# Centred residual rows in the last score bank, block maxima over pairs for the weights, the second feed-forward bank one group later

### What is the reference?

```python
x = x + attention(layernorm(x), W_Q, W_K, W_V)
x = x + ffn(layernorm(x), w_gate, w_up, w_down)

# attention: rotary q and k with a position scale, then
scores = q @ k.T
p = softmax(scores) * 0.9 ** abs(n - m)        # decay after the softmax
return p @ v

# ffn (256 -> 704 -> 256), every operand of a product quantised in blocks of 16:
scale = maximum(max(abs(block)) / 6, 1e-12)
q = nearest of (0, .5, 1, 1.5, 2, 3, 4, 6) to abs(block / scale), signed, * scale
h = silu(xq @ gate_q.T) * (xq @ up_q.T)
return hq @ down_q.T
```

### What does the change do?

The centred residual rows (`xc`) and their block maxima (`xam`) are placed in score bank 3 instead of `xv` and a buffer; ScalarE no longer waits for the tile before to be quantised, and TensorE waits ahead of bank 3 for the scaling that reads `xc`. The second hT transpose moves one group later in TensorE's order, with the slots numbered as before. The clamp of the weights' block maxima is a maximum over pairs with a constant, and the multiplication by a sixth moves to ScalarE. At the start the identity loads first and TensorE does 30 and 12 more transposes of it (`WARM`).

```diff
@@ -43,6 +43,7 @@
 RING = 3
 XR, LAG, LATER = 8, 5, 3
 W_SLOTS = 3
+WARM = (30, 12)
 W_FROM, W_CHUNKS = 2, 10
 V_SPLIT = (10, 12, 14, 0, 1, 3, 5, 7)
 V_LOAD = (8, 9, 12, 14, 15, 1, 3, 5)
@@ -98,9 +99,9 @@
                 take("xqT", s - 2)
             if g + 2 < len(gs):
                 take("pT", s - 1, g + 2)
-            if g == max(len(gs) - LATER, 0) and has(s - LAG):
-                take("hT", s - LAG, 0)
-                take("hT", s - LAG, 1)
+            for h in range(2):
+                if g == min(max(len(gs) - LATER, 0) + h, max(len(gs), 1) - 1) and has(s - LAG):
+                    take("hT", s - LAG, h)
         if has(s - 2):
             for p in range(len(PIECES)):
                 take("gu", s - 2, p)
@@ -147,8 +148,8 @@
 
         gate_in, down_in = sb("gate_in", [P, WC]), sb("down_in", [P, WC])
         w_stage, w_exp = [gate_in[:, :], hq_buf[:, 0:WC], down_in[:, :]], h_buf[0][:, :]
-        wam, wrs = xv[:, 0:WB], xe[:, 0:WB]
-        ws = [xq[:, 0:WB], xq[:, P:P + WB], xv[:, P:P + WB]]
+        wam, wrs = xv[:, 0:2 * WB].rearrange("p (b a) -> p b a", a=2), xe[:, 0:WB]
+        ws = [xq[:, 0:WB], xq[:, P:P + WB], xe[:, P:P + WB]]
         st1, mv1, var1, rstd1 = sb("st1", [P, CT, 6]), *([sb(f"{n}{i}", w) for i in range(2)] for n, w in (("mv1", [P, CT, 3]), ("var1", [P, CT]), ("rstd1", [P, CT])))
         st2, mv2, var2, rstd2, rstd6 = sb("st2", [P, 6]), sb("mv2", [P, 2]), sb("var2", [P, 1]), sb("rstd2", [P, 1]), sb("rstd6", [P, 1])
         aggr_pad = sb("aggr_pad", [P, 1])
@@ -157,7 +158,7 @@
         psum_row = sb("psum_row", [P, 2, 2])
         zero, exp_ready = sb("zero", [P, 1]), sb("exp_ready", [P, 1])
         rsum, rinv = sb("rsum", [P, 2]), sb("rinv", [P, 1])
-        xam, xs, xrs = (sb(n, [P, XB]) for n in ("xam", "xs", "xrs"))
+        xs, xrs = (sb(n, [P, XB]) for n in ("xs", "xrs"))
         ham, hrs, hs = sb("ham", [P, HB]), sb("hrs", [P, HB]), [sb(f"hs{i}", [P, HB]) for i in range(2)]
 
 
@@ -190,6 +191,8 @@
         score = ctx.enter_context(nc.psum_tensor("score", [P, 4, CH], F32))
         ring = [ctx.enter_context(nc.psum_tensor(f"ring{i}", [P, CH], F32)) for i in range(RING)]
         acc = ctx.enter_context(nc.psum_tensor("acc", [P, 2, D], F32))
+
+        xc, xam = score[:, 3, 0:D], score[:, 3, D:D + XB]
         pv_out, dn_out = acc[:, 0, :], acc[:, 1, :]
         t_bank = [ring[0], ring[1]]
         v_bank = [ring[2][:, :].rearrange("p (t d) -> p t d", t=2), acc[:, :, :]]
@@ -197,7 +200,7 @@
         ident_in, decay_in, wqkv_in = sem("ident_in"), sem("decay_in"), [sem(f"w_{n}_in") for n in ("q", "k", "v")]
         w_loaded = [sem(f"w_{n}_loaded") for n in ("gate", "up", "down")]
         constants_set, eps_set, wqkv_hi, wqkv_lo = sem("constants_set"), sem("eps_set"), sem("wqkv_hi"), sem("wqkv_lo")
-        w_step, w_rounded, w_levelled, w_quant = sem("w_step"), sem("w_rounded"), sem("w_levelled"), sem("w_quant")
+        w_step, w_scaled, w_rounded, w_levelled, w_quant = sem("w_step"), sem("w_scaled"), sem("w_rounded"), sem("w_levelled"), sem("w_quant")
         x_loaded = [sem(f"x_loaded{i}") for i in range(2)]
         tab_loaded = [sem(f"tab_loaded{i}") for i in range(NC)]
         ln1_stat, ln1_var, ln1_rstd, centred, xn_ready = sem("ln1_stat"), sem("ln1_var"), sem("ln1_rstd"), sem("centred"), sem("xn_ready")
@@ -343,11 +346,11 @@
                 src = q_dram[bass.ds(j + t // T if more else j, 1), t % T // CT, :, :, t % CT * P:(t % CT + 1) * P]
                 sp.dma_start(q_raw[t % 2][:], src.rearrange("o p k n -> p (o k) n")).then_inc(q_back[t % 2], 16)
 
+            sp.dma_start(ident[:], eye).then_inc(ident_in, 16)
             chunk_x(0, 1, 0, False)
             for i, w in ((1, WK), (0, WQ), (2, WV)):
                 sp.dma_start(w_raw[:, i * KT * D:(i + 1) * KT * D].rearrange("p (k n) -> p k n", k=KT),
                              w.rearrange("(k p) n -> p k n", p=P)).then_inc(wqkv_in[i], 16)
-            sp.dma_start(ident[:], eye).then_inc(ident_in, 16)
             chunk_x(0, 1, 1, False)
             chunk_tab(0)
             chunk_x(0, 1, 2)
@@ -498,8 +501,15 @@
                                      lambda m, k: w_in[m][:, k, 2 * D:3 * D], range(KT))
                     mm.then_inc(v_filled, 1)
 
+            def warm(n):
+
+                for i in range(n):
+                    pe.transpose(ring[2][:, 0:P], ident[:], ident[:])
+
             pe.wait_ge(ident_in, 16)
+            warm(WARM[0])
             chunk_x(0, 0)
+            warm(WARM[1])
             for i in range(B):
                 for c in range(NC):
                     chunk(i, c, ahead(i, c, 1))
@@ -525,6 +535,8 @@
                             pe.wait_ge(rotated, 2 * NCH - 1 + o // 2 + PRIME)
                     elif o == 0:
                         pe.wait_ge(exped, 2 * g)
+                    if o == 3 and has(at, s - 2):
+                        pe.wait_ge(xq_step, (tile(at, s - 2) + 1) * NSTEP_XQ - 2)
                     mm = product(score[:, o, :], lambda a, k: q_st[s % 2][:, a, k, :],
                                  lambda m, k: keys[m][:, k, o * CH:(o + 1) * CH], range(KT))
                     if o % 2:
@@ -564,7 +576,8 @@
             def attend(at, t, meanwhile, later):
                 if not has(at, t):
                     meanwhile()
-                    later()
+                    later(0)
+                    later(1)
                     return
                 gs = groups(t % T)
                 edges = edges_at(at, t)
@@ -593,13 +606,15 @@
                         meanwhile()
                     if g + 2 < len(gs):
                         group(at, t, g + 2)
-                    if g == max(len(gs) - LATER, 0):
-                        later()
-
-            def h_transposed(at, t):
-                if has(at, t):
-                    pe.wait_ge(hq_ready, tile(at, t) + 1)
-                    for h, ks in enumerate((range(0, CT), range(CT, HK))):
+                    for h in range(2):
+                        if g == min(max(len(gs) - LATER, 0) + h, len(gs) - 1):
+                            later(h)
+
+            def h_transposed(at, t, h):
+                if has(at, t):
+                    for ks in (range(0, CT), range(CT, HK))[h:h + 1]:
+                        if h == 0:
+                            pe.wait_ge(hq_ready, tile(at, t) + 1)
                         dst = slot(at, "hT", t, h)
                         for j, k in enumerate(ks):
                             mm = pe.transpose(dst[:, j * P:(j + 1) * P], hq[t % 2][:, k * P:(k + 1) * P], ident[:])
@@ -636,7 +651,7 @@
                     pe.wait_ge(v_split, 2 * NC)
                 for i in ((range(4), range(4, 9))[s] if at[2] is first_plan and s < 2 else ()):
                     weights(at, i)
-                attend(at, s - 1, lambda: x_transposed(at, s - 2), lambda: h_transposed(at, s - LAG))
+                attend(at, s - 1, lambda: x_transposed(at, s - 2), lambda h: h_transposed(at, s - LAG, h))
                 gate_up(at, s - 2)
                 down(at, s - LAG)
 
@@ -701,6 +716,13 @@
                 else:
                     chunk_v(i, c)
 
+            def weights_scaled(u):
+
+                n, part = divmod(u - W_FROM, W_CHUNKS)
+                if 0 <= n < 3 and part == 2:
+                    act.wait_ge(w_step, n * NSTEP_W + 2)
+                    act.activation(ws[n], wrs, ACT.Copy, scale=SIXTH).then_inc(w_scaled, 1)
+
             def queries(at, s):
 
                 g = tile(at, s)
@@ -715,6 +737,7 @@
                 for c in range(NC):
                     if i == B - 1 and c == NC - 1:
                         queries(first, 0)
+                    weights_scaled(i * NC + c)
                     chunk(i, c)
 
 
@@ -762,9 +785,7 @@
                 if has(at, t):
                     g = tile(at, t)
                     act.wait_ge(ln2_mean, g + 1)
-                    if has(at, t - 1):
-                        act.wait_ge(xq_ready, g)
-                    act.activation(xv[:], x_res[:, t % XR, :], ACT.Identity, bias=mv2[:, 0:1], scale=-1.0).then_inc(x_centred, 1)
+                    act.activation(xc, x_res[:, t % XR, :], ACT.Identity, bias=mv2[:, 0:1], scale=-1.0).then_inc(x_centred, 1)
 
             def gate(at, t, meanwhile):
                 if not has(at, t):
@@ -976,12 +997,6 @@
 
                 return then, wait, lambda: n[0]
 
-            def scales(then, wait, am, s, rs):
-
-                then(dve.tensor_scalar(s, am, SIXTH, 1e-12, ALU.mult, ALU.max))
-                wait()
-                then(dve.reciprocal(rs, s))
-
             def exponent(then, v, e):
                 then(dve.tensor_scalar(e.bitcast(I32), v.bitcast(I32), EXPONENT, None, ALU.bitwise_and))
 
@@ -1052,20 +1067,23 @@
                 n, part = divmod(u - W_FROM, W_CHUNKS)
                 if not 0 <= n < 3 or part > 5:
                     return
-                then, wait, count = chain(w_step, n * NSTEP_W + (0, 1, 3, 4, 5, 6)[part])
```

(30 more changed lines are left out.)

### What did one profiled run look like?

How to read it: one execution, slowest core, us unless ns; L and a number is a source line. 1 busy time by engine, 2 the same in 40 slices (tenths; PEclk the granted TensorE clock), 3 DMA queues, 4 the chain that set the end, 5 groups by cost and what they waited for, 6 DMA issues and landing times.

```text
span 2644.8 us, 51900 instructions
## 1 busy us (share of the span) xinstructions
PE 2578.5 (97%) x16146; PEld 2310.8 (87%) x16146; DVE 2151.9 (81%) x4784; ACT 1516.3 (57%) x2966; POOL 1851.8 (70%) x1919
## 2 busy tenths in 40 slices
PE   8999999999999999999999999999999999999997
PEld 7888878988998889988998889888998899888987
DVE  8999878878888788878888788878887888878886
ACT  5666555556565555556555555555555555555554
POOL 6999947666766666767766676666676776667665
PEclk9999999999999999999999999999999999999999
DMA  7777510121111311121112111131113111211110
GB/s 278 282 282 271 192 35 29 33 91 56 39 37 41 105 35 41 38 98 41 41 33 90 58 39 37 41 105 33 43 35 99 42 41 33 87 60 39 37 37 21
DMA packets 163479, 203.37 MB, mean 77 GB/s; under 512 B 15184, under 2 KB 116752, under 8 KB 163216
## 3 DMA queue, kind: packets, MB, share of 16 engines
q1 hardware_dynamic: 163216, 200.01, 23.2%
HBM read 103.42 MB, written 77.59 MB: 68 GB/s over the span
## 4 chain that ended last, share of the span: by engine, by line
PE 80%; DVE 4%; issue 1%; ACT 1%; POOL 1%; DVEq 0%; POOLq 0%
PE score L463 26%; PE ring L463 18%; PE acc L587 18%; PE acc L463 9%; PE ring L556 5%; PE ring L605 3%; DVE smax L1137 2%; DVE xqT L1124 1%; PE acc L627 1%; PE ring L547 1%; ACT xqT L723 0%; DVE nmax L1140 0%; POOL h_buf L932 0%; DVE hT L1124 0%; POOL h_buf L926 0%
## 5 line engine op out<-in xcount | busy, mean ns | idle before, releaser
L463 PE MATMUL score<-keys,q_st 128*128 128x512 f32 x3072 | 773.2, 401 | 18.0 <-issue 11.9
L463 PEld LDWEIGHTS score<-keys,q_st 128*128 128x128 f32 x3072 | 562.8, 190 | 135.7 <-issue 16.9
L911 POOL TENSOR_TENSOR probs<-probs,decay 128x512 f32<-128x512 f32 (+3 forms) x416 | 454.4, 1105 | 179.3 <-ACT probs L753 179.3
L587 PE MATMUL acc<-vals,pT 128*128 128x256 f32 x3984 | 534.4, 285 | 1.6 <-DVE pT L1124 1.6
L1137 DVE TENSOR_REDUCE smax<-score 128x1 f32<-128x1024 f32 x256 | 313.4, 1224 | 245.8 <-PE score L463 244.2
L463 PE MATMUL ring<-w_gu,xqT 128*128 128x512 f32 (+1 forms) x2304 | 509.2, 375 | 0.0
L587 PEld LDWEIGHTS acc<-vals,pT 128*128 128x128 f32 x3984 | 494.6, 189 | 8.1 <-DVE pT L1124 3.3
L723 ACT ACTIVATE pT<-ring 128x512 fp32r<-128x512 f32 (+3 forms) x432 | 226.4, 534 | 453.0 <-PE ring L556 445.4
L463 PEld LDWEIGHTS ring<-w_gu,xqT 128*128 128x128 f32 x2304 | 419.3, 188 | 62.6
L1124 DVE TENSOR_TENSOR pT<-ring,pT 128x512 fp32r<-128x512 f32 (+3 forms) x432 | 250.9, 606 | 68.9 <-ACT pT L723 67.8
L917 POOL TENSOR_TENSOR xv<-xv,xe 128x256 f32<-128x256 f32 x128 | 93.8, 733 | 277.1 <-DVE xv L993 277.1
(11 more groups left out here) (128 smaller groups left out, 4544.7 us busy)
## 6 DMA issues: line engine op xcount, KB each, us to landing
k_dram<-keys SPq DMA_DIRECT2D x56, 512.0 KB, 4.6
keys<-k_dram SPq DMA_DIRECT2D x56, 512.0 KB, 7.5
edge<-vals SPq DMA_DIRECT2D x288, 64.0 KB, 2.0
q_raw<-q_dram SPq DMA_DIRECT2D x129, 128.0 KB, 2.6
x_in<-X SPq DMA_DIRECT2D x32, 512.0 KB, 4.5
q_dram<-q_stage SPq DMA_DIRECT2D x32, 512.0 KB, 5.6
x_res<-X SPq DMA_DIRECT2D x128, 128.0 KB, 2.0
out<-x_res SPq DMA_DIRECT2D x128, 128.0 KB, 1.7
```

What stands on the lines that cost most here:

```text
L463: mm = pe.matmul(dst, stat(a, k), mov(m, k), start=i == 0, stop=ends and i == n - 1)
L587: mm = pe.matmul(pv_out, pT[g % 2][:, a, j * P:(j + 1) * P], edge[place][:] if kb in edges else vals[m][:, kb, :], start=i == 0, stop=i == ...
L911: op = pool.tensor_tensor(probs[:, k0:k1], probs[:, k0:k1], decay[:, off + k0:off + k1], ALU.mult)
```

### How long did it take before?

| what | value |
|---|---|
| median of the runs | 2640.75 us |
| profiled execution, its own time | 2646.61 us |
| profiled execution, span | 2644.8 us, granted clock 0.995 |
| PE (matmul) busy | 2578.5 us, 97% |
| VectorE busy | 2151.9 us, 81% |
| GpSimd busy | 1851.8 us, 70% |
| ScalarE busy | 1516.3 us, 57% |
| chain that ended last | PE 80%, DVE 4%, ACT 1%, POOL 1%, issue 1% |
| products with the values, L587 | 3984, 534.4 us (0.134 us each) |
| PE idle before L605, for VectorE's xqT L1124 | 13.3 us, 38 times |
| PE idle before the scores, for issue | 11.9 us, 6 times |
| PE idle before the first transposes, L472 | 10.6 us, once |

### What was expected?

TensorE was taken as the bound; 2640.75 us less 23 for the second hT transpose's wait and 2 for the opening gave 2615.7 us, range 2602 to 2632, with 0.87 for faster by over 0.2%.

### Faster or slower?

Run time went down by 1.6%.

The changed kernel takes 2599.98 us (median of 4 runs, 2599.13 to 2602.3) against 2641.32 us (2639.51 to 2645.39): ratio 0.9843, 95% interval 0.9826 to 0.986. The profiled execution took 2602.3 us, its span is 2597.8 us, 47.0 us under that of before, whose profiled execution (2646.61 us) was slower than its median.

What follows compares the result with a forecast made beforehand.

Steps and rivals of the forecast that it cites:

- What bounds the kernel, and which wait goes: TensorE, busy 97% of the span; in three-group steps the second hT transpose waits until VectorE has emptied the xqT bank.
- The size of that term: Second hT wait: some 80 of 128 steps lose about 0.33 us, 26 us in all; 23 us taken as gained.
- a row with 0.28 us and one with 0.66 us: Profile examples of the second hT wait, giving the range lost in a three-group step; with four groups nothing.
- upper bound: Idle time before the hT transposes, 47.0 us over 114 waits, less 0.11 us each: 34 us; lower bound 13.3 us.
- The sum: 2640.75 us less 23 for the hT order and 2 for the opening: 2615.7 us.
- Nothing of the score bank or the clamp lies on the path: Wait for centred rows in score bank 3 ends some 4 us before TensorE comes there; neither it nor the clamp gains.
- The later exponentials are taken in by slack: ScalarE's exponentials start up to 1.6 us later; VectorE's idle 1.24 us and GpSimd's slack absorb it; otherwise about 2680 us.
- The opening gives 2 us: At the start, added transposes run while TensorE idles: 2.5 us back on first projection products, 0.5 us lost to identity's load.
- the 2.5 us that the prediction expected back: Part of the first twelve projection products' 5.49 us, against 3.01 us for later twelve, expected back from added transposes.

### Why was the prediction wrong?

The change made the kernel 41.3 us faster (2641.3 to 2600.0 us), and two things did it. Taking the second hT transpose one group later removed a wait of TensorE in every step whose band has three groups. In the profiles the steps, nearly all of it those with three groups, give 32.6 us. And the instructions added elsewhere moved TensorE's loop in its program, so that a stall at the head of its iterations, 15.1 us over six jumps back, fell to 0.3 us. A kernel with only these two, the new order and 99 instructions that only wait, put ahead of the loop in place of all the rest, took 2599.4 us. The whole change with 157 such instructions ahead of the loop, which moved its end back to where it had been against blocks of 256 instructions, took 2641.8 us: in its profile the stalls give 28.4 us, and the first measured step ends 7.7 us later, partly by the waits themselves.

- *What bounds the kernel, and which wait goes.* Right. The prediction named TensorE as the bound, and as the wait that goes the one of the second hT transposes (quantised feed-forward rows) until VectorE has emptied the bank of the xqT transposes. With only the order changed the three-group steps take what they take in the changed kernel; with only the order put back, an iteration takes 284.1 us instead of 280.07.
- *The size of that term, about 0.33 us a step and 23 us counted.* This step failed. The prediction had a row with 0.28 us and one with 0.66 us, set the mean near the short one, and then cut 26 to 23 us without a reason. By step the loss is 0.28 to 0.30 us in five of ten steps, 0.41 to 0.51 in three, 0.68 in one and 0.78 in another, 4.2 us in sixteen. Over the trace 32.6 us were won, close to the 34 us that the prediction had worked out from all idle time before the line as its upper bound and then discounted.
- *The sum has no term for the loop's head.* This is the other failed step, and it took the time out of the range of 2602 to 2632 us: the steps' 32.6 us alone give some 2609. The page before had the row: scores waiting 11.9 us in 6 places for "issue" (for nothing that the profile shows), one behind each jump back. Whether a change that adds instructions moves it was not asked. By the length of step 0 these stalls were 15.1 us before and 0.3 us after. With the order alone, at the old place, they grew to 32.7 us and the kernel took 2627.8 us, against 2644.3 beside it: 17 us won of some 33.
- *Nothing of the score bank or the clamp lies on the path.* Right. VectorE was 90 us less busy (2151.9 to 2061.7 us), and the kernel without those parts was as fast. The new wait ahead of bank 3 ended early: the scaling that reads the bank stood at 873.14 us, and the half with bank 3 began at 877.14 us. Timeline of the changed kernel:

```profile
873.14 0.47 DVE L1227 SCALAR_TENSOR_TENSOR xv<-score,rstd,xrs 128x256 f32<-128x256 f32 x1
...
876.87 1.23 DVE L1156 TENSOR_REDUCE smax<-score 128x1 f32<-128x1024 f32 x1 [1.00 <-PE score L466]
...
877.14 3.04 PE L466 MATMUL score<-keys,q_st 128*128 128x512 f32 x12
```

- *The later exponentials are taken in by slack.* Right: VectorE still idles 1.00 us ahead of those maxima, and the four-group steps are as long as before (19.05 and 19.02 us). Only in the drained steps at the end, with no scores to fill in, were 1.2 us lost.
- *The opening gives 2 us.* It came in one profile and not in the other, and the whole time does not show it. In the changed kernel's profile the first twelve projection products fell from 5.49 to 3.90 us, but started at 15.85 us instead of 13.93, and the next twelve start at 20.38 us (20.29 before). TensorE had been idle from 8.9 to 11.7 us, the granted clock was 0.50 (the level of 1.2 GHz) from 11.0 to 17.7 us, and the last twelve added transposes ran until 16.2 us where the operand was ready at 15.0; the rows' load landed 1.2 us later than before. With the same opening and only the order of the hT transposes put back, the rows landed 0.3 us later than before, TensorE was idle for 1.2 us, the clock stayed at 1.00 (2.4 GHz), the first twelve products took 3.03 us, and the next twelve start at 18.10 us, 2.2 us earlier than before. So the 2.5 us that the prediction expected back can be had, but not in every execution. The first scores come no sooner for it: at 320.8 and 317.9 us in these two, and at 320.7 and 316.3 us before and with the new order alone, both without the added transposes. Opening of the changed kernel, timeline:

```profile
3.42 5.47 PE L507 MATMUL ring<-ident 128*128 128x128 f32 x30 [3.42 <-DMA ident<-eye]
...
11.67 1.97 PE L475 MATMUL ring<-ident,x_in 128*128 128x128 f32 x8 [2.78 <-DVE x_in L1125]
...
13.43 2.77 PE L507 MATMUL ring<-ident 128*128 128x128 f32 x12
...
14.30 0.69 DVE L1037 TENSOR_TENSOR xT<-ring,xT 128x512 fp32r<-128x512 f32 x1 [0.16 <-ACT xT L688]
...
15.85 3.90 PE L466 MATMUL score<-xT,w_in 128*128 128x512 f32 x12
...
20.38 3.00 PE L466 MATMUL score<-xT,w_in 128*128 128x512 f32 x12
```

The same with the order put back:

```profile
10.75 1.09 PE L475 MATMUL ring<-ident,x_in 128*128 128x128 f32 x8 [1.19 <-DVE x_in L1125]
...
13.87 3.03 PE L466 MATMUL score<-xT,w_in 128*128 128x512 f32 x12 [0.72 <-DVE xT L1037]
...
18.10 3.00 PE L466 MATMUL score<-xT,w_in 128*128 128x512 f32 x12
```

The stretch from 11.0 to 17.7 us in the changed kernel and then with the order put back (us, PE busy, granted clock, DMA share, GB/s):

```profile
11.00:17.70 6.70, 6.03 (x24) 0.50 0.46 167
```

```profile
11.00:17.70 6.70, 5.63 (x36) 1.00 0.79 270
```

As to the stall's mechanism: each kernel with stalls has 147 instruction packets on TensorE's queue, each without has 141, one fewer for each of the six jumps. Where the stall is, a packet comes between 2.5 us ahead of the jump and 2.1 us behind it; where it is not, the last one ahead comes 8 to 10 us ahead, and the next 0.6 to 1.9 us behind does no harm. And the later that packet, the longer the stall: 0.4 to 0.8 us where it came over 2 us ahead, 1.8 to 4.1 us at 1.1 to 0.4 us ahead, 3.0 to 5.8 us from 0.1 us ahead to 0.6 us behind, 6.2 to 7.1 us at 1.6 to 2.1 us behind. With the new order, the old place and only 1/32 of the keys' reload at the loop's end, the stalls fell from 32.7 to 6.4 us and the time from 2627.8 to 2604.9 us. So the place of the code and the full DMA engines make the stall together; that what TensorE waits for is a late fetch of its instructions is inferred from the packets' times. The Trainium skill, in "Runtime: NRT & Kernel Launch", section "Instruction fetch mechanics", says that instructions come in blocks of 16 KiB (256 instructions) over a DMA queue, and that a taken branch to a block not held "forces a DMA fetch of the target page before execution can continue". The trace agrees: 16 KB packets, and a stall that appears at the jump only, though a jump alone makes none (0.3 us over six in the changed kernel). Which packet holds the loop's head the trace does not tell, and why the stalls grew once the steps were shorter was not isolated; that the jump then comes sooner behind the start of the reload (11.2 us instead of 13.1) fits, but is only argued. Two places of the loop were tried, one in four kernels and one in three, so it is not shown either that the effect repeats every 256 instructions, or whether the loop's start or its end decides.

### What carries over to other kernels?

A small wait that recurs at every step is best sized step by step: take the length of each kind of step from the trace, and don't cut down a sum of idle time without a reason. Before crediting a change with a gain, or writing it off, look at the engine's "issue" waits at a loop's head and at the number of its instruction packets; some instructions that only wait, ahead of the loop (99 and 157 here), tell whether the place of the code made the difference. The heavy reload at the end of an iteration made most of the stall here (2627.8 us with it, 2604.9 with 1/32 of it), so it may pay to keep a reload and the jump apart; moving it was not tried. And an effect of a microsecond at the opening needs more than one profile: the same opening gave 2.2 us in one and nothing in another.

### What did the runs show of the hardware?

- Moving a loop of 3915 TensorE instructions (counted in the program) 99 instructions further on took 28 us off the kernel (2627.8 to 2599.4 us), over six jumps back.
- With the stalls the executions of one kernel spread over up to 11.5 us (2638.1 to 2649.6 us in ten runs); without them three of four lay within 0.5 us (2599.2 to 2599.6 us), the fourth at 2603.1 us.
- Idle waits are not free even on a waiting engine: 157 instructions of two satisfied waits each moved the first added transposes from 3.4 to 17.8 us, and 99 of them the first row transposes from 10.6 to 11.6 us. Both give 0.11 to 0.12 us an instruction (17.8/157 and 11.6/99), an estimate that leaves other work at the start out of account.
- Added transposes of the identity shortened the twelve products behind them from 5.49 to 3.90 us in a profile where the granted clock was 0.50 from 11.0 to 17.7 us, behind 2.8 us of idle TensorE, and to 3.03 us in two where it was 1.00 under these products. So they don't secure the clock by themselves.
- The profile's clock row did not show the slow start: it reads 1.00 for the first 14 us and the 13 us after before the change, yet the first twelve products took 0.46 us each (5.49/12) and the next 0.25 (3.01/12).
